# Adding three results in PSUM by products with the identity, in place of two VectorE additions

**Profile.** The page is one execution under the profiler, slowest core; times in us unless marked ns, Lnnn a source line. Parts: engine busy times, 40 slices in busy tenths (PEclk is TensorE's granted clock), DMA queues, the critical chain, the costliest instruction groups (busy, mean ns, idle before and its releaser), DMA issues. The chain is left out here.

```text
span 1298.6 us, 50411 instructions
## 1 busy us (share of the span) xinstructions
PE 1051.4 (81%) x18070; PEld 862.3 (66%) x18087; DVE 1014.3 (78%) x1940; ACT 857.2 (66%) x1600; POOL 713.0 (55%) x986
## 2 busy tenths in 40 slices
PE   1289999999999999999999737776683999999400
PEld 1268888888878788888878534555463888888400
DVE  6578898988888888989898575654552888888488
ACT  5467777777777777777777457776572656656273
POOL 3455555555555556555555257376472777777500
PEclk9689999999999999999999956787796999999855
DMA  3411111111111111111111091011132333322174
GB/s 104 162 44 38 41 36 44 37 40 37 38 39 36 39 35 42 35 41 35 44 37 30 16 305 54 19 50 37 38 82 62 88 86 84 86 83 72 48 214 135
DMA packets 113462, 84.31 MB, mean 65 GB/s; under 512 B 17123, under 2 KB 107236, under 8 KB 113268
## 3 DMA queue, kind: packets, MB, share of 16 engines
q1 hardware_dynamic: 104692, 66.57, 19.0%
q0 software_dynamic: 8704, 16.87, 4.2%
HBM read 51.96 MB, written 32.45 MB: 65 GB/s over the span
## 5 line engine op out<-in xcount | busy, mean ns | idle before, releaser
L301 POOL TENSOR_TENSOR logits<-logits,inverse_sums 128x512 f32<-128x512 f32 x128 | 136.2, 1085 | 182.6 <-DVE inverse_sums L516 182.6
L566 ACT ACTIVATE mapped_values<-ring_psum 128x512 f32<-128x512 f32 x256 | 152.8, 597 | 105.5 <-PE ring_psum L672 95.7
L856 POOL DMA_INDIRECT results_dram<-e_y,e_numbers x144 | 169.6, 1178 | 73.3 <-DVE e_y L827 25.7
L672 PE MATMUL ring_psum<-value_map_parts,ctxT_parts 128*64 128x512 bf16 x1536 | 178.0, 381 | 0.0
L1081 POOL DMA_INDIRECT slots_dram<-m_rows,rows_to_fill x128 | 131.8, 1029 | 78.9 <-issue 43.6
L400 DVE TENSOR_TENSOR keys_and_queries<-ring_psum,bias_cols 128x512 f32<-128x512 f32 x256 | 166.6, 684 | 8.5 <-PE ring_psum L658 8.5
L882 ACT ACTIVATE e_hidden<-e_up_psum,up_biases 128x256 f32<-128x256 f32 x288 | 112.8, 475 | 79.6 <-PE e_up_psum L920 69.0
L672 PEld LDWEIGHTS ring_psum<-value_map_parts,ctxT_parts 128*64 128x64 bf16 x1536 | 89.5, 111 | 64.8 <-issue 2.0
L726 PE MATMUL out_psum<-mapped_values,probs_turned_sb 128*64 128x128 f32 x2048 | 125.9, 276 | 0.7 <-ACT probs_turned_sb L561 0.7
L493 DVE TENSOR_REDUCE row_maximum<-scores_and_gates_psum 128x8 f32<-128x512 f32 x128 | 82.4, 685 | 54.8 <-PE scores_and_gates_psum L686 54.8
L726 PEld LDWEIGHTS out_psum<-mapped_values,probs_turned_sb 128*64 128x64 f32 x2048 | 110.5, 137 | 11.8 <-issue 10.8
(11 more groups left out here) (213 smaller groups left out, 3087.7 us busy)
## 6 DMA issues: line engine op xcount, KB each, us to landing
e_rows<-slots_dram SPq DMA_DIRECT2D x72, 129.0 KB, 2.1
c_results<-results_dram SPq DMA_DIRECT2D x16, 512.0 KB, 3.8
gate_sides_dram<-gate_sides SPq DMA_DIRECT2D x1, 4800.0 KB
gate_sides_tile<-gate_sides_dram SPq DMA_DIRECT2D x256, 18.8 KB, 1.6
x_tile<-in_x SPq DMA_DIRECT2D x64, 64.0 KB, 1.8
ctxT_tile<-in_ctxT SPq DMA_DIRECT2D x64, 64.0 KB, 1.9
key_centres<-key_table_dram SPq DMA_DIRECT2D x64, 64.0 KB
x_again<-in_x SPq DMA_DIRECT2D x64, 64.0 KB, 1.8
```

Of the source, the lines that this page charges most:

```text
L301: pool.tensor_tensor(z[:, u, heads, :], z[:, u, heads, :], inv[:, u, heads].unsqueeze(2).to_broadcast([P, HP, S]), ALU.mult).then_inc(p_s, 1)
L566: act.activation(vp[:, n // 2, n % 2 * K4:(n % 2 + 1) * K4, :], ring[n % 3][:, :, :], ACT.Copy).then_inc(ve_s, 1)
L672: mm = pe.matmul(out, cT[:, u, cpart, toks], bmap[:, bpart, e * HP * P + n % 2 * BANK:e * HP * P + (n % 2 + 1) * BANK], start=(k == 0), st ...
L856: pool.indirect_dma_start(results, bass.IndirectOffsetOnAxis(idn[:, q, k:k + 1], 0), y[:, q, k, :], None, bounds_check=2 * T * P - 1, oob_ ...
```

**Starting point.**

| | us |
|---|---|
| median of 3 runs (lowest, highest) | 1299.59 (1298.83, 1300.43) |
| the profiled execution | 1300.48 |
| its span in the profile | 1298.6 |
| first load of the combination issued | 1228.50 |
| its first scaling begins | 1232.35 |
| last output instruction ends | about 1295.5 |

**Reference program.**

```python
combined = jnp.einsum('teh,te->th', eo * 0.1, w)     # two experts a token
shared = (gelu(xf @ sw_up + sb_up) @ sw_down + sb_down) * 0.1
out = shared + combined
out = out / (jnp.max(jnp.abs(out), axis=-1, keepdims=True) + 1e-06)
...
x = x + out
```

**Modification.** TensorE gets a program in the combination. For each turn it multiplies the identity with the 128 x 512 shared results, the first and the second scaled results, all fp32, and accumulates the three products in one PSUM bank; four banks take the place of the two sum buffers. The first product waits for the output of four turns before (from the fifth turn on), the others for ScalarE. VectorE loses its two additions and reads the sum from PSUM, in the maximum and in the four output instructions.

```diff
--- before.py
+++ after.py
@@ -1411,13 +1411,14 @@
     W = 4
     ld = [sem(f"c_results_loaded{v}") for v in range(W)]
     st = [sem(f"c_out_stored{v}") for v in range(W)]
-    first_s, second_s, sum_s, both_s, top_s, inv_s, fin = (sem(n) for n in (
-        "c_first_scaled", "c_second_scaled", "c_first_and_shared", "c_both_added", "c_top_steps", "c_top_inverted", "c_final"))
+    first_s, second_s, both_s, top_s, inv_s, fin = (sem(n) for n in (
+        "c_first_scaled", "c_second_scaled", "c_all_added", "c_top_steps", "c_top_inverted", "c_final"))
     with ExitStack() as c_:
         def sb(n, s, dt=F32):
             return c_.enter_context(nc.sbuf_tensor(n, s, dt))
-        res, part, acc = sb("c_results", [P, W, Q, 2, P]), sb("c_scaled", [P, W, 2, Q, P]), sb("c_sum", [P, 2, Q, P])
+        res, part = sb("c_results", [P, W, Q, 2, P]), sb("c_scaled", [P, W, 2, Q, P])
+        acc = c_.enter_context(nc.psum_tensor("c_sum_psum", [P, W, Q, P], F32))
         top, o = sb("c_top", [P, 2, Q]), sb("c_out", [P, W, Q, P])
         block = c_.enter_context(nc.Block())
@@ -1462,17 +1463,26 @@
             run_tiles(act, C, W, body)
+        @block.tensor
+        def _(pe):
+            def body(c, v, i, first, last):
+                own = acc[:, v, :, :].rearrange("p q n -> p (q n)")
+                if not (isinstance(c, int) and c < W):
+                    pe.wait_ge(fin, c - W + 1)
+                pe.matmul(own, w["ident"][:, :], w["shared"][:, at(c, Q), :].rearrange("p q n -> p (q n)"), start=True, stop=False)
+                pe.wait_ge(first_s, c + 1)
+                pe.matmul(own, w["ident"][:, :], part[:, v, 0, :, :].rearrange("p q n -> p (q n)"), start=False, stop=False)
+                pe.wait_ge(second_s, c + 1)
+                pe.matmul(own, w["ident"][:, :], part[:, v, 1, :, :].rearrange("p q n -> p (q n)"), start=False, stop=True).then_inc(both_s, 1)
+
+            run_tiles(pe, C, W, body)
+
         @block.vector
         def _(dve):
             def body(c, v, i, first, last):
                 u = v % 2
-                dve.wait_ge(first_s, c + 1)
-                dve.tensor_tensor(acc[:, u, :, :], part[:, v, 0, :, :], w["shared"][:, at(c, Q), :], ALU.add).then_inc(sum_s, 1)
-                dve.wait_ge(second_s, c + 1)
-                dve.wait_ge(sum_s, c + 1)
-                dve.tensor_tensor(acc[:, u, :, :], acc[:, u, :, :], part[:, v, 1, :, :], ALU.add).then_inc(both_s, 1)
                 dve.wait_ge(both_s, c + 1)
-                dve.tensor_reduce(top[:, u, :], acc[:, u, :, :], X, ALU.max, apply_absolute_value=True).then_inc(top_s, 1)
+                dve.tensor_reduce(top[:, u, :], acc[:, v, :, :], X, ALU.max, apply_absolute_value=True).then_inc(top_s, 1)
                 dve.wait_ge(top_s, 2 * c + 1)
                 dve.tensor_scalar(top[:, u, :], top[:, u, :], 1e-5, None, ALU.add).then_inc(top_s, 1)
                 dve.wait_ge(top_s, 2 * c + 2)
@@ -1481,7 +1491,7 @@
                     dve.wait_ge(st[v], 16 * i)
                 dve.wait_ge(inv_s, c + 1)
                 for q in range(Q):
-                    ins = dve.scalar_tensor_tensor(o[:, v, q, :], acc[:, u, q, :], top[:, u, q:q + 1], tile_of(w["x2"], c, q), ALU.mult, ALU.add)
+                    ins = dve.scalar_tensor_tensor(o[:, v, q, :], acc[:, v, q, :], top[:, u, q:q + 1], tile_of(w["x2"], c, q), ALU.mult, ALU.add)
                 ins.then_inc(fin, 1)
             run_tiles(dve, C, W, body)
```

**Outcome.** The kernel now needs 1.3% less time.

| | before | after |
|---|---|---|
| median (lowest to highest) | 1300.01 us (1298.83 to 1302.09) | 1282.66 us (1281.6 to 1283.73) |
| ratio, 95% interval | | 0.9865 (0.9848 to 0.9882) |
| span of the profiled execution | 1298.6 us | 1280.9 us |
| first load of the combination issued | 1228.50 | 1227.63 |
| from there to the end of the span | 70.1 us | 53.3 us |

The account below looks back on a forecast made before the run. VectorE was taken to bound the combination, then TensorE. Turns ending near 1236.5 and 1241.3 us, fourteen more to 1280, then VectorE and store gave 1285.5 against 1298.6, 13 us less; predicted 1287 us, range 1282 to 1300.

Parts of the forecast that it names:

- What bounded the stage: Combination: VectorE sets the pace at 3.87 us a turn; its two additions, 1.52 us a turn, leave the path, 24 us in all.
- What would bound it next: Combination after the change: TensorE becomes slower than 2.4 us a turn, at 5.1 us slow or 2.65 us at full clock.
- The price of an fp32 product: TensorE in the combination: 512 columns cost 1.7 us at the slow pace, 0.9 us at the full clock.
- The first turn: Start of the combination: TensorE's last product of this turn ends near 1236.5 us.
- The clock: TensorE in the combination: starts at 1.2 GHz, rises in the second turn, whose last product ends near 1241.3 us.
- The feared case: Combination: clock stays at 1.2 GHz or falls back at short waits; sixteen 5.1 us turns, about 1320 us; chance of slower 0.10.
- The later turns: Combination: fourteen turns after the second, at 2.65 to 2.85 us each, end near 1280 us.
- The reserve: Later turns, up to 2.85 us: loads and stores need 2.2 us a turn at 355 GB/s, with little room.
- a tail: End of the combination: VectorE's last turn, 2.4 us, and the store, 3 us, put the end near 1285.5 us.

**Why the prediction was right, and where its sizes were off.**

**What bounded the stage: right.** The forecast was that VectorE sets the pace, and that its two additions leave the path of every turn, 24 us in all. In the kernel before, VectorE's two additions of 128 x 512 (0.76 us each from start to start) lay on the path of every turn. With the additions left where they were and only the sum moved to four PSUM banks, the kernel took 1299.59 us against 1300.24 us (ratio 0.9999): buffers and PSUM are not the cause. With the additions taken away and nothing in their place it took 1275.78 us, 24.5 us less than the same 1300.24 us. The main cause of the 17 us is that both additions left VectorE, whose turn of 3.84 us bounded the stage, for TensorE, whose turn of 2.58 us bounds it now. Measured from VectorE's first maximum to its last, the fifteen turns went from 57.6 to 38.9 us.

**What would bound it next: right.** The forecast was that TensorE, with three fp32 products a turn, would set the pace and give back a part of the 24 us. It does: 2.576 us a turn, three products of 0.86 us, and no gap in TensorE's work from 1232.80 to 1275.45 us. With a fourth product a turn the kernel took 1296.36 us, and its stage was 12.8 us longer, fifteen times 0.86. Without any product or addition the stage was 6.3 us shorter still, which is what TensorE costs: 2.5 us before the first maximum and 0.25 us in each turn after it. It is so little because the others are close: with two products a turn, and the shared results left out, ScalarE, VectorE and at one point a load held the turn at 2.37 us.

**The price of an fp32 product: right to 5%.** The forecast took it from products of 128 columns, 0.43 us at 1.2 GHz, times four: 1.7 us, and 0.9 us at 2.4 GHz from transposes' single passes. Measured: 1.71 and 0.86 us, in two records each. The forecast took the products of 128 columns for slow ones without a row of the clock at their time, and the rows of that time give 1.00, as this one (start and end of the window, its length, busy time of each engine, PEclk, DMA share, GB/s):

```profile
22.00:26.00 4.00, 4.00 (x26) 3.77 (x26) 3.90 (x4) 0.00 (x0) 0.00 (x0) 1.00 0.00 0
```

The changed kernel bears the forecast out: 512 columns cost 1.71 us at a granted clock of 0.50 and 0.86 us at 1.00, so 0.43 us for 128 columns is the pace of the lower level. Why the rows give 1.00 there stays open. Had 0.43 us been the price at the full clock, a turn would by this estimate have lasted 5.1 us in place of the old 3.84, a loss.

In the middle stage of the kernel before, bf16 products of 512 columns start 0.215 us after one another at the full clock, so fp32 costs four times as much:

```profile
805.07 0.38 PE L1364 MATMUL s_up_psum<-m_xT_parts,expert_parts 128*128 128x512 bf16 x1
805.29 0.38 PE L1365 MATMUL s_up_psum<-m_xT_parts,expert_parts 128*128 128x512 bf16 x1
805.50 0.38 PE L1366 MATMUL s_up_psum<-m_xT_parts,expert_parts 128*128 128x512 bf16 x1
```

The Trainium skill, in "FP8 and Floating Point Precision", section "TensorE Precision Notes", says that true FP32 takes four passes through the array; by that rule the trace agrees, 0.86 us for four times 0.215.

**The first turn: sized too short.** The forecast put its last product's end near 1236.5 us, 8.0 us after the first load's issue. Its own rows give 1237.0: the first scaling begins at 1232.35 us, half of 2.44 us later the first results are scaled, and two products of 1.7 us follow. Measured were 8.95 us, in the main since the first of these products takes 2.08 us in the chain of waits and not 1.7. That the measured end, 1236.58 us, agrees with the forecast is luck: in this trace the stage began 0.9 us earlier than in the one before.

**The clock: right in kind, too late by 2 us.** The forecast was that TensorE starts at 1.2 GHz and rises after about 6 us of products, as once in the middle stage, so that the second turn's last product ends near 1241.3 us. It rose at 1236.9 us, 4.1 us after the first product that had ScalarE's results, and the second turn's last product ended at 1239.39 us, 2.8 us after the first turn's in place of 4.8. The feared case, a clock that stays down or falls back, did not come: it stayed at 1.00 through all later turns.

**The later turns: sized too long.** The forecast allowed 2.65 to 2.85 us, for the product at 0.9 us and for a DMA near its limit. Fourteen turns took 36.06 us, 2.576 each, and ended at 1275.45 us where 1280 was forecast. The DMA moved up to 337 GB/s (in the window from 1264 us), and in the kernel without products or additions it fed a ScalarE that, once started, never waited, at 2.34 us a turn. The reserve for it was not needed.

Counted from the first load's issue, the stage was forecast at 57.0 us and took 53.3: 0.95 us more in the first turn, 2.0 less in the second, 2.6 less in the later ones, and a tail of 5.4 us as forecast. That is 3.7 us less; with the 0.9 us by which the stage began earlier, which was not forecast, it makes the 4.6 us between the forecast end of 1285.5 us and the span of 1280.9 us. The timed 1282.66 us lies 4.3 us below the forecast 1287, and only just above the lower end of its range, 1282 to 1300 us.

**What to carry to other kernels.**

Work moved from the bounding engine to an idle one is worth the old turn less the new longest turn, not the work removed: here 3.84 less 2.58 us, though 1.5 us left VectorE. Price the idle engine at the clock it will have: the same three products are 2.58 us a turn at 2.4 GHz, and at 1.2 GHz, by an estimate of three times the 1.71 us measured, 5.1 us, slower than before. Loads that wait for an engine of the same stage speed up with it, so a wait for a load in the old trace need not be a limit; look at the DMA's share of the same window instead (0.70 before, 1.01 after; this stage shows up to 1.11, since the share adds up the time of packets and can pass 1).

**What was not expected of the hardware.**

- The time from TensorE's resumed work to the rise of the clock was not the same in all kernels, by one trace of each. It was 4.1 us in the changed kernel, 3.9 us with two products a turn and 4.0 us with four, each from the first product with ScalarE's results, but 6.1 us with three more products ahead of the first turn, there from the first of these, where the work was unbroken from the start. The Trainium skill, in "TensorE: Matmul & The Clock Gate", section "What's actually happening", says that the point of transition varies by 500 ns either way, with where the first matmul lands. The traces agree that it varies; from 3.9 to 6.1 us they show a larger spread, and what it depends on was not tried.
- The clock did not fall in the short waits of this stage. With two products a turn TensorE waits for ScalarE in nearly every turn and is still granted 1.00 (window of that kernel):

```profile
1244.00:1248.00 4.00, 3.14 (x6) 0.89 (x6) 3.63 (x14) 3.72 (x14) 0.00 (x0) 1.00 1.09 354
```

- The middle stage of the kernel before shows windows of 10 us with TensorE 71 to 92% busy at a mean clock between 0.66 and 0.84, that is, part of the time at either level. What sets these apart from the window above was not tried.
